# A six-layer decoder on one core: seven kinds of TensorE output share a ring of four PSUM banks, under new issue lists

## The diff under test

The banks project (2), turned (1) and wide (1) become one ring of four banks of the same size. Inputs, units, turns, transposed probability pairs, normalised tokens, gates and values take the next bank of the ring in the order in which TensorE fills them; the pair ("turned", 3, 1) takes the bank two further and does not move the ring on, so that 37 fills leave a whole number of rounds. The counting semaphores that ran over all fills are replaced by one for each kind, and the wait ahead of a fill is worked out from what the same bank held before (fill_before). All four lists are laid out anew: the normalised tokens are transposed behind the input and the second pair of quad 1 rather than ahead of them, the value products start between the last units, and the pairs of quads 0 and 2 stand further behind their scores. The table load of exp that had an entry of its own is taken out, and the pair of scaled heads is released by one semaphore at its end in place of two. Slot 1 is written out ahead of the loop of the first layer. The arithmetic is the same.

```diff
@@ -35,10 +35,8 @@
 BAND = TILES * P
 
 
-FILLS = 22
-DVE_READS = 2
 ROTATIONS = 8
-WIDE_FILLS = 7
+RING = 4
 WEIGHT_PIECES = (6, 6, 4, 3, 3, 3)
 LAYER_PIECES = sum(WEIGHT_PIECES)
 PIECES_UPTO = [sum(WEIGHT_PIECES[:blk]) for blk in range(len(WEIGHT_PIECES) + 1)]
@@ -64,50 +62,89 @@
 
 
 PE_ORDER = [
-    ("scores", 0), ("mix", 3), ("unit", 1, 0), ("unit", 1, 1), ("project_out", 0), ("unit", 1, 2), ("unit", 1, 3),
-    ("turned", 0, 0), ("project_out", 1), ("turned", 0, 1), ("turn", 1, 0), ("turn", 1, 1),
-    ("scores", 1), ("mix", 0), ("turn", 1, 2), ("unit", 1, 4), ("unit", 1, 5), ("turn", 1, 3), ("turned", 1, 0), ("norm_turn",),
-    ("input",), ("turned", 1, 1),
-    ("scores", 2), ("mix", 1), ("unit", 0, 0), ("unit", 0, 1), ("gate", 0), ("turned", 2, 0), ("unit", 0, 2), ("gate", 1),
-    ("unit", 0, 3), ("turned", 2, 1), ("gate", 2),
-    ("scores", 3), ("mix", 2), ("value", 0), ("turn", 0, 0), ("unit", 0, 4), ("value", 1), ("down", 0), ("turn", 0, 1),
-    ("turn", 0, 2), ("value", 2), ("down", 1), ("turned", 3, 0), ("unit", 0, 5), ("turn", 0, 3), ("turned", 3, 1), ("down", 2),
+    ("scores", 0), ("mix", 3), ("unit", 1, 0), ("unit", 1, 1), ("unit", 1, 2), ("project_out", 0), ("unit", 1, 3),
+    ("project_out", 1), ("turned", 0, 0), ("turned", 0, 1), ("turn", 1, 1),
+    ("scores", 1), ("mix", 0), ("turn", 1, 2), ("turn", 1, 0), ("unit", 1, 4), ("unit", 1, 5), ("turn", 1, 3), ("turned", 1, 0),
+    ("input",), ("turned", 1, 1), ("norm_turn",),
+    ("scores", 2), ("mix", 1), ("unit", 0, 0), ("unit", 0, 1), ("gate", 0), ("gate", 1), ("unit", 0, 2), ("gate", 2),
+    ("value", 0), ("unit", 0, 3), ("turned", 2, 0), ("value", 1), ("turned", 2, 1),
+    ("scores", 3), ("mix", 2), ("value", 2), ("down", 0), ("unit", 0, 5), ("unit", 0, 4), ("down", 1), ("turn", 0, 3),
+    ("turn", 0, 1), ("turned", 3, 0), ("turn", 0, 2), ("turn", 0, 0), ("down", 2), ("turned", 3, 1),
 ]
 ACT_ORDER = [
-    ("out", 3), ("unit", 1, 0), ("unit", 1, 1), ("exp", 0, 0), ("exp", 0, 1), ("unit", 1, 2), ("unit", 1, 3), ("copied", 0, 0),
-    ("copied", 0, 1), ("split_high", 0, 0), ("turn", 1, 0), ("turn", 1, 1), ("split_high", 0, 1), ("exp", 1, 0), ("turn", 1, 2),
-    ("out", 0), ("unit", 1, 4), ("exp", 1, 1), ("unit", 1, 5), ("turn", 1, 3), ("copied", 1, 0), ("input",), ("copied", 1, 1),
-    ("norm_turn",), ("exp", 2, 0), ("unit", 0, 0), ("exp", 2, 1), ("unit", 0, 1), ("gate", 0), ("copied", 2, 0), ("out", 1),
-    ("unit", 0, 2), ("gate", 1), ("unit", 0, 3), ("copied", 2, 1), ("gate", 2), ("exp_table",), ("exp", 3, 0), ("value", 0),
-    ("split_high", 1, 0), ("turn", 0, 0), ("split_high", 1, 1), ("unit", 0, 4), ("out", 2), ("value", 1), ("exp", 3, 1),
-    ("turn", 0, 1), ("turn", 0, 2), ("value", 2), ("copied", 3, 0), ("unit", 0, 5), ("turn", 0, 3), ("copied", 3, 1),
+    ("exp", 0, 0), ("out", 3), ("unit", 1, 0), ("exp", 0, 1), ("unit", 1, 1), ("unit", 1, 2), ("split_high", 0, 0),
+    ("split_high", 0, 1), ("unit", 1, 3), ("copied", 0, 0), ("copied", 0, 1), ("turn", 1, 1), ("exp", 1, 0), ("exp", 1, 1),
+    ("turn", 1, 2), ("turn", 1, 0), ("unit", 1, 4), ("unit", 1, 5), ("turn", 1, 3), ("copied", 1, 0), ("out", 0), ("input",),
+    ("copied", 1, 1), ("norm_turn",), ("exp", 2, 0), ("unit", 0, 0), ("unit", 0, 1), ("exp", 2, 1), ("gate", 0), ("unit", 0, 2),
+    ("out", 1), ("gate", 1), ("gate", 2), ("unit", 0, 3), ("value", 0), ("copied", 2, 0), ("copied", 2, 1),
+    ("split_high", 1, 0), ("exp", 3, 0), ("value", 1), ("exp", 3, 1), ("unit", 0, 5), ("out", 2), ("unit", 0, 4),
+    ("split_high", 1, 1), ("value", 2), ("turn", 0, 3), ("turn", 0, 1), ("turn", 0, 2), ("turn", 0, 0), ("copied", 3, 0),
+    ("copied", 3, 1),
 ]
 DVE_ORDER = [
-    ("mask", 0, 0), ("mask", 0, 1), ("out", 3), ("rotate", 1, 0), ("rotate", 1, 1), ("scale", 0, 0), ("scale", 0, 1),
-    ("rotate", 1, 2), ("rotate", 1, 3), ("add_out",), ("mask", 1, 0), ("norm_stats",), ("mask", 1, 1), ("scale", 1, 0),
-    ("norm_apply",), ("scale", 1, 1), ("split_low", 0, 0), ("out", 0), ("input",), ("mask", 2, 0), ("mask", 2, 1),
-    ("norm_turn",), ("scale", 2, 0), ("rotate", 0, 0), ("split_low", 0, 1), ("rotate", 0, 1), ("scale", 2, 1), ("out", 1),
-    ("rotate", 0, 2), ("rotate", 0, 3), ("mask", 3, 0), ("value", 0), ("low", 0), ("value", 1), ("mask", 3, 1), ("low", 1),
-    ("scale", 3, 0), ("value", 2), ("scale", 3, 1), ("low", 2), ("out", 2), ("split_low", 1, 0), ("split_low", 1, 1),
-    ("residual",),
+    ("mask", 0, 0), ("mask", 0, 1), ("scale", 0, 0), ("out", 3), ("rotate", 1, 0), ("rotate", 1, 1), ("scale", 0, 1),
+    ("rotate", 1, 2), ("rotate", 1, 3), ("add_out",), ("mask", 1, 0), ("mask", 1, 1), ("norm_stats",), ("scale", 1, 0),
+    ("scale", 1, 1), ("norm_apply",), ("split_low", 0, 0), ("out", 0), ("input",), ("mask", 2, 0), ("norm_turn",),
+    ("mask", 2, 1), ("split_low", 0, 1), ("rotate", 0, 0), ("rotate", 0, 1), ("scale", 2, 0), ("rotate", 0, 2), ("scale", 2, 1),
+    ("value", 0), ("out", 1), ("rotate", 0, 3), ("low", 0), ("mask", 3, 0), ("value", 1), ("mask", 3, 1), ("split_low", 1, 0),
+    ("low", 1), ("scale", 3, 0), ("value", 2), ("out", 2), ("low", 2), ("scale", 3, 1), ("residual",), ("split_low", 1, 1),
 ]
 POOL_ORDER = [
     ("rotate", 1, 0), ("rotate", 1, 1), ("rotate", 1, 2), ("rotate", 1, 3), ("norm_stats",), ("rotate", 0, 0), ("rotate", 0, 1),
-    ("norm_turn",), ("rotate", 0, 2), ("rotate", 0, 3),
+    ("rotate", 0, 2), ("norm_turn",), ("rotate", 0, 3),
 ]
 SHIFT_WIDE = 112
+ODD_FILL = ("turned", 3, 1)
+
 
 UNIT_AT, TRANSPOSE_AT = [{}, {}], [{}, {}]
+
+
+RING_FILLS, RING_BANK = [], []
+_next = 0
 for _item in PE_ORDER:
     if _item[0] in ("unit", "turn"):
-        _g, _u = _item[1:]
-        (UNIT_AT if _item[0] == "unit" else TRANSPOSE_AT)[_g][_u] = len(UNIT_AT[_g]) + len(TRANSPOSE_AT[_g]) + 1
-UNITS_DONE = [max(UNIT_AT[g].values()) for g in range(GROUPS)]
-TURNS_DONE = [max(TRANSPOSE_AT[g].values()) for g in range(GROUPS)]
+        _at = (UNIT_AT if _item[0] == "unit" else TRANSPOSE_AT)[_item[1]]
+        _at[_item[2]] = len(_at) + 1
+    if _item[0] in ("unit", "turn", "turned", "input", "norm_turn", "gate", "value"):
+        for _half in range(HALVES if _item[0] == "input" else 1):
+            RING_FILLS.append((_item, _half))
+            if _item == ODD_FILL:
+                RING_BANK.append((_next + RING // 2) % RING)
+            else:
+                RING_BANK.append(_next)
+                _next = (_next + 1) % RING
+assert _next == 0
 VALUES_DONE = [max(UNIT_AT[g][4], UNIT_AT[g][5]) for g in range(GROUPS)]
 
 
-ROTATED_AT = {2 + 10 * g + UNIT_AT[g][u]: (g, u) for g in range(GROUPS) for u in range(4)}
+def bank_of(item, half=0):
+    return RING_BANK[RING_FILLS.index((item, half))]
+
+
+def is_filled(n, item):
+
+    kind = item[0]
+    if kind in ("unit", "turn"):
+        return 0 <= n < STEPS if item[1] else -1 <= n < STEPS - 1
+    if kind == "input":
+        return -1 <= n < STEPS - 1
+    if kind == "turned":
+        return 0 <= n < STEPS
+    return 1 <= n <= STEPS
+
+
+def fill_before(n, item, half=0):
+
+    at, slots = RING_FILLS.index((item, half)), 0
+    j = at
+    while slots > -3:
+        j -= 1
+        if j < 0:
+            j, slots = j + len(RING_FILLS), slots - 1
+        if RING_BANK[j] == RING_BANK[at] and (not isinstance(n, int) or is_filled(n + slots, RING_FILLS[j][0])):
+            return n + slots, RING_FILLS[j]
+    return None
 
...
     slot(Slot(0, ffn=False, next_batch=1))
 
+    slot(Slot(1, next_batch=2, ffn_batch=0, chunk=0))
     for layer in range(DEPTH):
-        with eng.Fori(1, BATCH - 1) as b:
+        with eng.Fori(1 if layer else 2, BATCH - 1) as b:
...
-        project = [ctx.enter_context(nc.psum_tensor(f"project{i}", [P, GROUP], FP32)) for i in range(2)]
+
+        ring = [ctx.enter_context(nc.psum_tensor(f"ring{i}", [P, GROUP], FP32)) for i in range(RING)]
         score = [ctx.enter_context(nc.psum_tensor(f"score{i}", [P, GROUP], FP32)) for i in range(2)]
-        turned = ctx.enter_context(nc.psum_tensor("turned", [P, GROUP], FP32))
         mix = ctx.enter_context(nc.psum_tensor("mix", [P, 2, TOKENS], FP32))
-        wide = ctx.enter_context(nc.psum_tensor("wide", [P, 2, TOKENS], FP32))
         acc = ctx.enter_context(nc.psum_tensor("acc", [P, TILES, DIM], FP32))
...
-        filled, act_read, dve_read = sem("filled"), sem("act_read"), sem("dve_read")
+        input_filled, input_read, input_split = sem("input_filled"), sem("input_read"), sem("input_split")
+
+        unit_filled, unit_read = ([sem(f"{name}{g}") for g in range(GROUPS)] for name in ("unit_filled", "unit_read"))
+        turn_filled, turn_read = ([sem(f"{name}{g}") for g in range(GROUPS)] for name in ("turn_filled", "turn_read"))
...
-            def bank_free(x, m):
-
-                y = x - 2
-                step = m
-                if y <= 0:
-                    y, step = y + FILLS, m - 1
-                if isinstance(step, int) and step < 0:
+            def bank_free(s, item, half=0):
+
```

(132 more changed lines are left out.)

74 lines of the change are left out of this document (35 added, 39 removed).

## What the kernel has to compute

```
def attn_layer(x, Wqkv, qs, ksc, Wo):            # 16 heads of 64
    q, k, v = split(x @ Wqkv)
    q, k = l2norm(q) * qs, l2norm(k) * ksc
    q = q * cos * scale + rotate_half(q) * sin * scale
    k = k * cos / scale + rotate_half(k) * sin / scale
    sim = einsum(q, k) * 8, masked to a causal window of 64..128 keys
    return (softmax(sim) @ v) @ Wo

def ffn_layer(x, g, bln, W1, b1, W2, b2):        # inner width 682
    a, gate = split(layernorm(x, g, bln) @ W1 + b1)
    return a * gelu(gate) @ W2 + b2

for i in range(6):
    x = attn_layer(shift_tokens(x), ...) + x
    x = ffn_layer(shift_tokens(x), ...) + x
```

## Baseline

| | before |
|---|---|
| time, median of 3 | 2921.83 us (2921.08 to 2923.07) |
| the profiled execution's own time | 2921.92 us |
| its span | 2920.1 us |
| TensorE (PE) busy | 2776.2 us, 95% |
| TensorE weight load (PEld) busy | 2447.4 us, 84% |
| VectorE (DVE) busy | 2311.1 us, 79% |
| ScalarE (ACT) busy | 1978.6 us, 68% |
| GpSimd (POOL) busy | 1362.4 us, 47% |
| mean granted TensorE clock | 0.988 |

### Profiler output for the unedited kernel

One profiled execution on the slowest core, in us unless ns is written; L12 is line 12 of the kernel. 1 busy time (PEld: TensorE's weight loads), 2 busy tenths in 40 slices (PEclk: granted clock), 3 DMA queues, 4 the chain that ended last, 5 costly groups with the idle time before them and its releaser, 6 DMA issues. The chain is left out here.

```text
span 2920.1 us, 80983 instructions
## 1 busy us (share of the span) xinstructions
PE 2776.2 (95%) x26408; PEld 2447.4 (84%) x26408; DVE 2311.1 (79%) x7881; ACT 1978.6 (68%) x5719; POOL 1362.4 (47%) x1436
## 2 busy tenths in 40 slices
PE   8889999999999999999999999999999999999996
PEld 6668888888888888888888888888888888888885
DVE  5478888878888888888877888887888877887773
ACT  4367767767776776777667667766776776676663
POOL 4454444535444453544445454544444453545440
PEclk9999999999999999999999999999999999999997
DMA  5212132333213324221333222143213233110110
GB/s 163 73 37 82 63 107 76 133 98 109 82 63 107 114 82 138 83 82 63 122 102 127 81 91 82 63 141 128 83 64 106 76 133 99 54 31 23 38 26 21
DMA packets 140063, 251.67 MB, mean 86 GB/s; under 512 B 14718, under 2 KB 78728, under 8 KB 138632
## 3 DMA queue, kind: packets, MB, share of 16 engines
q1 hardware_dynamic: 139224, 249.36, 26.0%
q10 hardware_dynamic: 688, 0.39, 0.0%
HBM read 137.72 MB, written 80.55 MB: 75 GB/s over the span
## 5 line engine op out<-in xcount | busy, mean ns | idle before, releaser
L904 PE MATMUL project<-w_qkv,xT 128*128 128x512 f32 x3456 | 892.0, 402 | 16.6 <-DVE with_sin L1275 11.8
L904 PEld LDWEIGHTS project<-w_qkv,xT 128*128 128x128 f32 x3456 | 621.9, 188 | 154.9 <-issue 12.4
L1179 POOL TENSOR_SCALAR sums_sq<-sums_sq 128x8 f32<-128x8 f32 x384 | 92.2, 240 | 1243.8 <-DVE sums_sq L1270 1238.3
L1124 ACT ACTIVATE probs<-probs,shift 128x128 f32<-128x128 f32 x1536 | 595.2, 390 | 73.6 <-DVE shift L1343 73.2
L1343 DVE CUSTOM_DVE_ANT_0 probs<-score,mask,query_scale 128x128 f32<-128x128 f32 x1536 | 439.8, 347 | 161.4 <-PE score L996 150.6
L959 PE MATMUL wide<-nT,w_up 128*128 128x256 f32 x3456 | 478.9, 288 | 13.8 <-ACT gates L1105 3.6
L959 PEld LDWEIGHTS wide<-nT,w_up 128*128 128x128 f32 x3456 | 439.8, 191 | 44.7 <-ACT gates L1105 24.0
L1355 DVE TENSOR_SCALAR probs<-probs,sums 128x128 f32<-128x128 f32 x1536 | 426.6, 341 | 13.6
L1073 ACT ACTIVATE with_sin<-project 128x512 f32<-128x512 f32 x384 | 230.5, 600 | 188.8 <-PE project L904 188.5
L1188 POOL TENSOR_TENSOR sums_sq<-sums_sq,half 128x8 f32<-128x8 f32 x192 | 321.4, 1674 | 16.0
L1185 POOL TENSOR_TENSOR query_scale<-sums_sq,half 128x8 f32<-128x8 f32 x192 | 317.7, 1655 | 22.2 <-POOL sums_sq L1179 12.3
(11 more groups left out here) (119 smaller groups left out, 4656.4 us busy)
## 6 DMA issues: line engine op xcount, KB each, us to landing
w_parts_scratch<-staging SPq DMA_DIRECT2D x120, 519.0 KB, 3.0
staging<-in_w_next SPq DMA_DIRECT2D x60, 519.0 KB, 5.0
w_qkv<-w_parts_scratch SPq DMA_DIRECT2D x20, 1536.0 KB, 9.2
v_mid<-v SPq DMA_DIRECT2D x192, 128.0 KB, 2.3
w_up<-w_parts_scratch SPq DMA_DIRECT2D x20, 682.0 KB, 6.3
y_in<-y_scratch SPq DMA_DIRECT2D x48, 256.0 KB, 3.7
res<-y_scratch SPq DMA_DIRECT2D x48, 256.0 KB, 2.7
y_scratch<-res SPq DMA_DIRECT2D x40, 256.0 KB, 4.1
```

The source lines that it names most:

```text
L904: last = pe.matmul(project[(x - 1) % 2][:], xT[a][:, h, t * P:(t + 1) * P], w_qkv[w][:, h, c, g, :], start=(h == 0 and (a, w) == PASSES[0] ...
L1124: last = act.activation(probs[:, k, cols], probs[:, k, cols], ACT.Exp, bias=shift[:, k, i:i + 1], scale=-1.0, accum_out=sums[:, k, i:i + 1])
```

## A guess before measuring

The prediction took TensorE to bound the kernel, with only its waits able to go: 20, 20, 9 and 5 us, together 54, less perhaps 3 us of new waits, about 51 us less, giving 2871 us, between 2825 and 2925 us.

## Measured

New time over old: 0.9608, so faster.

The changed kernel takes 2807.18 us (2803.55 to 2809.57, 4 runs) against 2921.45 us (2919.49 to 2923.07, 4 runs): 114 us less, ratio 0.9608 with a 95% interval of 0.9591 to 0.9625. The profiled execution took 2803.55 us, its span is 2801.4 us.

The account below looks back on a forecast made before the run.

Parts of the forecast that it names:

- That TensorE is the limit and only its waits can go: Steady stretches: TensorE busy 483.94 and 484.28 of 500 us, VectorE 413.31 and 411.52; TensorE's work unchanged, only waits can go.
- That the room was about 85 us, since TensorE was busy 484 of 500 us: Over roughly 2,700 us of slots: 16 us in each 500, about 3.2%, or some 85 us of TensorE waits.
- four listed waits: TensorE's waits for scaled probabilities 40.0, normalised tokens 28.0, a bank a rotation reads 11.8, rotated parts 10.6 us; 90.4 in all.
- wait for normalised tokens: TensorE ahead of the tokens' transpose, moved behind the input and a probability pair: 20 of 28 us expected back.
- rotated banks ahead of a unit: TensorE's wait for a bank that a rotation still reads; four banks in place of two: 9 of 11.8 us expected back.
- rotated parts ahead of a turn: TensorE's wait ahead of a turn; turns ordered by readiness: 5 of 10.6 us expected back.
- wait for scaled probabilities: TensorE ahead of probability pairs; quads 0 and 2 further behind their scores, 1 and 3 close: 20 of 40 us back.
- the distance of the pairs from their scores: Pairs of quads 0 and 2 stand further behind their scores in the new lists: 20 of 40 us expected back.
- That the ring takes up bursts and the move of the tokens' transpose pays: Four banks take up rotation bursts ahead of units, 9 of 11.8 us; the tokens' later transpose gives 20 of 28 us.
- That VectorE's order might cost more than is won: VectorE, 82% busy, delivers later in 48 slots: 2994 us at 1.5 us each, 2946 us likelier; slower had chance 0.16.

## Afterwards

### Why the prediction got the direction right and the size wrong

The forecast was 2871 us, 51 us less, from 2825 to 2925 us; the kernel took 2807.18 us, 114 us less than 2921.45 us.

**That TensorE is the limit and only its waits can go: right.** Its 26408 matmuls are the same, and its busy share rose from 95% to 97% of a shorter span. The weight loads' busy time hardly moved (2447.4 and 2442.5 us), and of the 118.7 us by which the span fell, 113.8 us were idle time between them. The mean granted clock rose from 0.988 to 0.993, with which a few us may go.

**That the room was about 85 us, since TensorE was busy 484 of 500 us: wrong, and the step that failed.** The busy share hides waits. Matmul records overlap: the six of a unit (one projection into one bank) last about 0.40 us each and are through in some 1.55 us. So a wait can lie under a record that is still open: where the gate and value products had to wait for ScalarE to read the one wide bank, the weight loads of the old kernel stood 24.0 us and the matmuls show 3.6 us. A steady stretch of 500 us held 4742 matmuls and now holds 4950. TensorE's idle time fell by 70 us and its busy time by 49 us at equal work; the forecast could not reach the second part, as it summed shown waits alone. The weight loads filled 428.99 of 500 us before and 447.08 after, so there was at least 4.2% to win, not 3.2%; from the old kernel alone one would have read that 71 of 500 us were idle between loads, an upper bound and not a size. The page "Perfetto Trace Analysis" of the Trainium skill, section "Identifying the Most-Contended Engine", states that matmul busy share is no good measure of how near a kernel is to its limit, and that the busy share of the weight loads is one. This case's traces agree, with +2.7% in the one and +4.2% in the other for 4.4% more work.

**That about 54 of 90 us of four listed waits would go: near in the sum, in part by luck.** They fell from 90.4 to 29.1 us, counting a new one for GpSimd. The wait for normalised tokens fell by 16 us where 20 were expected, rotated banks ahead of a unit by 8.4 where 9 were, and rotated parts ahead of a turn by all 10.6 where 5 were. The wait for scaled probabilities fell by 32 us where 20 were expected, and not where they were expected: the 20 were to come from the pairs of heads of quads 0 and 2 (a quad is four heads, in two pairs), which stand further behind their scores, but in the old kernel 37.6 of the 40.0 us stood at the first pair of quad 1 and 1.7 us at quads 0 and 2.

**Why the probabilities came earlier: missed, and it is the main cause of the measured outcome.** The forecast put it down to the distance of the pairs from their scores. But once a slot (one sequence's pass through a layer) VectorE was held while GpSimd ran its two 128x512 operations: the four scalings of the second pair of quad 0 took 2.76 us in place of 0.88 us, 87 us over the kernel, and all that VectorE did next came late, the first pair of quad 1 and the normalised tokens with it. The new VectorE list scales the first pair before the rotations, so the second is through before those two operations start. With GpSimd made to wait for this scaling, and nothing else changed, the old kernel took 2860.13 us, 58.5 us less. With the scaling of the first pair put back behind the rotations in the changed kernel, it took 2859.11 us, 52 us more. So about half of the 114 us comes from the two engines no longer meeting there.

**That the ring takes up bursts and the move of the tokens' transpose pays: right only together.** The other half, 2860 to 2807 us, comes from the new lists on the ring, and neither gives it by itself. The ring under the old lists took 2966.02 us, 46 us more than before, since kinds that had banks of their own now waited for one another (22.2 us of gates for rotations). The new lists on divided banks took 3642.28 us (275.0 us of waits for gates to be read, at a granted clock of 0.931). The later transpose of the tokens doesn't take their wait away by itself either: with the move on the ring, but VectorE held again, TensorE waited 27.3 us for them, against 28.0 us before; without the move and without the hold-up, 25.8 us; with the move and without the hold-up, 11.6 us. On the old banks the move cost 23.5 us, and that trace shows the weight loads waiting 35.0 us for the project banks that the inputs need. How the remaining 53 us divide over the entries of the lists, the ring and the dropped table load was not isolated. Against the run in which only GpSimd waited, the changed kernel's trace lacks about 14 us of TensorE's waits for normalised tokens and 7 us for rotated banks, and of the weight loads' waits the 23.8 us for ScalarE to read the gates.

**That VectorE's order might cost more than is won: did not come.** VectorE's work became 87 us shorter, and TensorE's wait for its scaled probabilities fell to 7.7 us.

### What to carry to other kernels

Compare the minimum, median and maximum of an operation before its mean: where the mean lies well above the median for operations of one shape (341 against 282 ns here), look for a place in the loop where another engine holds them, and then for who waits behind it: here one entry moved, or one wait added, was worth half of a large change. A sum of waits by line doesn't say at which of its uses they stand, so split it before putting them down to a use. Compare TensorE's progress by the matmuls started per stretch or by the weight loads, not by its busy share. Shared buffers and issue order were one design here: the ring under the old lists lost 46 us, the new lists without it 722 us, and both together won 114 us, so neither part could be judged by trying it alone.

### What the runs showed of the hardware

Two kinds of VectorE operation whose tensors are all in SBUF stood still while GpSimd ran an operation of 128x512: tensor_scalar of 128x128 took 282 ns (median) and 1386 ns at most, and tensor_tensor of 128x256 took 427 and 1527 ns.

```profile
L1355 DVE TENSOR_SCALAR probs<-probs,sums x1536: 272/282/1386, 152.3 to 2868.5; 128x128 f32<-128x128 f32 x192
```

Reductions were never held, though they too read SBUF alone: in the kernel before 96 of them ran beside such an operation and took 687 ns at most, like the others (691). The rotations' products, which read one operand from PSUM, were never held either (671 to 685 ns), and 190 of them ran beside the same GpSimd operations:

```profile
L1275 DVE TENSOR_TENSOR with_sin<-project,tables x384: 671/681/685, 130.6 to 2831.2; 128x512 f32<-128x512 f32 x192
```

GpSimd's power of 128x8, which lasts 1.67 us, held none of the 351 scalings that ran beside one and beside neither long operation (290 ns at most). GpSimd's own lateness cost less than the hold-up: made to wait, it stood 41.4 us for the scaling and the kernel was still 58.5 us faster.
